# Twelve-sublayer decoder on one core: weight-product chunks of the first stage dealt anew over its batches, second raw weight load issued later

## Chip, cores and metric

The kernel runs on one core of one Trainium2 chip. What is measured is the device time of one execution in microseconds (us), the median of several runs. Inputs are float32 and all work on the chip is float32.

## What is computed

Twelve sublayers act in turn on x of shape (4, 256, 256): each is x = layernorm(x + f(x)). Three of them matter here; the rest is unchanged.

```python
# sublayer 0, four batches: attention over the 16 heads of each token
qkv = x @ w_qkv.T + b_qkv                 # (4, 256, 3, 16 heads, 16)
attn = softmax(q @ k^T / 4)               # 16 x 16 per token
o = attn @ v                              # regrouped across tokens, then @ w_out.T + b_out

# sublayers 7 and 10: latent cross-attention; what touches the weights:
q_hk  = (hidden_q @ Wq.T)                 # H = 16 heads, K = 128
q_big = einsum('bshk,hkq->bshq', q_hk, w_kc_q)      # 192
q_r   = einsum('bshq,hqr->bhsr', q_big, W_qr)       # 64 (sublayer 10 rotates q_big first)
k_r   = einsum('bld,hdr->bhlr', kv_rope, W_kr)
ctx_lat = einsum('bhsd,hkd->bshk', ctx_c, w_kc_kv)
out   = ctx_lat @ Wo.T
```

Products of the weights alone (W_qr with W_kr, w_kc_kv with Wo, w_kc_q with Wq) do not depend on x. The kernel forms them once, during sublayer 0, and stores them in DRAM for sublayers 7 and 10.

## The kernel before

Each sublayer is a stage of its own with hand-written instruction streams for TensorE (PE), ScalarE (ACT), VectorE (DVE), GpSimd (POOL) and SyncE (SP), and a barrier at its end. The change touches the first stage alone, `head_attention`, which ends 233 us into the span.

**The stage's own work.** It walks over 4 batches i of 256 tokens, in two tiles t = 0 and 1 of 128 tokens. PE turns x (L462) and projects it (L3261, L3262); ACT copies xT (L444) and q, k, v (L3302) out of PSUM. The 16x16 scores of every token and the weighted sums of the values are products and sums on DVE and POOL: POOL multiplies for 9 heads (L3229), DVE for 7 (L3363), DVE sums both (L3371) and does the softmax (L3377 to L3385), with the exponential on ACT (L3308). SP writes o of each tile to a DRAM scratch called regroup (L3202) and reads a batch back as `regrouped` (L3207). PE turns it, ACT copies it (`oT`, L3328), PE multiplies it with the output weights (L453), and DVE adds and normalises (L367 to L394).

**Order.** DVE's `tail(i)` is: scores of (i, t=1), values of (i, 0), softmax end of (i, 1), the addition for batch i-1 (L367), scores of (i+1, 0), values of (i, 1). PE's `tail(i)` is: fold "a", `finish(i-1)` (turn regrouped, multiply out), `head(i+1)` (turn x, project t=0, fold "b", project t=1, fold "c"), fold "d". A fold named "b" or "c" inside `head(i+1)` carries the number i, so "b0" and "c0" stand in the head of batch 1. ACT's `tail(i)` is: exps(i, 1), fold "a", oT of i-1, then xT and the four takes of batch i+1, with exps(i+1, 0) and fold "b" after the first two and fold "c" after the last. The take of v for (i+1, 1) waits for DVE's values of (i, 1).

**The folds.** The products of the weights are cut into chunks, each a few matmuls into one of 4 PSUM banks (`Folds.RING`) and one copy by ACT (L3119). Sublayer 7 has 14: 0 to 3 QR (L3042), 4 to 7 OUT (L3049), 8 and 9 MID (L3067), 10 to 13 Q (L3074). Sublayer 10 has 24: 0 to 3 QR, 4 to 7 OUT, 8 to 23 BIG (L3091). MID needs QR, Q needs MID; before chunks 8 and 10 of sublayer 7 PE waits until ACT has copied every chunk before them, and chunk k always waits for the copy of chunk k-4. The dictionary `parts` says which chunks lie in which fold.

**Raw weights.** SP loads sublayer 7's raw weights when the kernel starts. After the fold "a1" ACT issues the store of sublayer 7's result (L3126, 2 MB) and then the load of sublayer 10's raw weights into the same space (L3028, 6 MB; L3029, 2 MB). After "d3" ACT issues the three stores of sublayer 10's result (L3129 to L3131). PE waits for the load before chunk 0 of sublayer 10; SP waits for all stores at the end of the stage.

Of the kernel before, what the change touches and what calls it, by code (L numbers as in the profile page):

```python
# [321 lines left out]
def shaped(ap, dims):  # L322
    if len(dims) < 2:
        return ap
    names = "abcdef"[:len(dims)]
    return ap.rearrange(f"p ({' '.join(names)}) -> p {' '.join(names)}", **dict(zip(names[1:], dims[1:])))
# [10 lines left out]
def start(pg, eng, n):  # L337

    eng.wait_ge(pg.inputs_loaded, pg.INPUT_LOADS)
    eng.wait_ge(pg.loaded[n], 16 * LOADS[n])  # L340
# [2796 lines left out]
def batches_apart(eng, head, tail, finish):  # L3137

    head(0)
    for i in range(B):  # L3140
        tail(i, i + 1 < B, i > 0)
    finish(B - 1)


def head_attention(pg, n):
# [7 lines left out]
    with Scope(nc, f"s{n}") as ctx:  # L3153
# [22 lines left out]
        w, wo = pg.w(n, "w", KD, 3 * D), pg.w(n, "wo", KD, D)  # L3176
        turn_bank, y_bank = pg.bank[2], pg.bank[4]
        folds = Folds(pg, ctx, [pg.bank[3], *pg.bank[5:8]])
        parts = {"a0": (7, range(0, 4)), "b0": (7, range(4, 8)), "c0": (7, range(8, 10)), "a1": (7, range(10, 14)),
                 "c1": (10, range(0, 4)), "a2": (10, range(4, 8)), "b2": (10, range(8, 12)), "c2": (10, range(12, 16)),  # L3180
                 "a3": (10, range(16, 20)), "d3": (10, range(20, 24))}
        folding = lambda at: at in parts and parts[at][0] in folds.layers

        def operands(stage, t, mine):
# [27 lines left out]
        with nc.Block() as block:  # L3212
            prefetch(pg, block, n, regroup_rows)

            @block.gpsimd
            def _(pool):
                start(pg, pool, n)

                def multiply(stage, i, t):
                    if stage == 0:  # L3220

                        acc.wait_emptied(pool, i, 1 + 2 * t)
                    else:
                        acc.wait_emptied(pool, i, 2 + 2 * t)
                        pool.wait_ge(probs_ready.sem, probs_ready.at(i, t + 1))

                    pool.wait_ge(summed[stage].sem, summed[stage].at(i, 2 * t))
                    in0, in1 = operands(stage, t, shares["pool"])
                    nc.gpsimd.tensor_tensor(pool_products[:, stage, :, :, :], in0, in1, ALU.mult)\  # L3229
                        .then_inc(pool_ready[stage].sem, 1)  # L3230

                def head(i):
                    body.stage_first(pool)
                    multiply(0, i, 0)

                def tail(i, more, before):
                    if more:
                        body.stage_next(pool, i)
                    multiply(0, i, 1)
                    multiply(1, i, 0)  # L3240
                    if more:
                        multiply(0, i + 1, 0)
                    if before:
                        body.roots(pool, i - 1)
                    multiply(1, i, 1)
                batches(pool, head, tail, lambda i: body.roots(pool, i))
# [45 lines left out]
            @block.scalar  # L3292
            def _(act):
                start(pg, act, n)
                acc.empty.give(act)
                turned_taken.give(act)

                def take(i, k, dst):
                    acc.wait_full(act, i, k)
                    width = dst.shape[-1] * (dst.shape[1] if len(dst.shape) == 3 else 1)  # L3300
                    src = acc.bank(k)[:, 0:width]
                    nc.scalar.activation(dst, shaped(src, (2, D)) if len(dst.shape) == 3 else src, ACT.Copy)\  # L3302
                        .then_inc(acc.empty.sem, 1)

                def exps(i, t):
                    act.wait_ge(shifted.sem, shifted.at(i, t + 1))

                    nc.scalar.activation(scores[:, t, :, :], scores[:, t, :, :], ACT.Exp, scale=1.0 / 16)\  # L3308
                        .then_inc(exps_ready.sem, 1)

                def head(i, before=None):
                    body.take_xT(act, i)
                    for t in range(T):
                        if before is not None:

                            act.wait_ge(summed[0].sem, summed[0].at(before, 2 * t + 2))
                        take(i, 1 + 2 * t, qkv[:, t, 0:2, :])
                        if before is not None:

                            act.wait_ge(summed[1].sem, summed[1].at(before, 2 * t + 2))  # L3320
                        take(i, 2 + 2 * t, qkv[:, t, 2, :])
                        if t == 0:
                            exps(i, 0)
                        fold("bc"[t], i - 1)

                def finish(i):
                    act.wait_ge(turned.sem, turned.at(i, 1))
                    nc.scalar.activation(oT[:], shaped(turn_bank[:], (KD, S)), ACT.Copy).then_inc(turned_taken.sem, 1)  # L3328

                def fold(at, i):  # L3330
                    if folding(f"{at}{i}"):
                        folds.scalar(act, *parts[f"{at}{i}"])
                    if at == "a" and i == 1 and 7 in folds.layers:
                        folds.store(act, 7)
                        if 10 in folds.layers:
                            folds.load(act, 10)
                    if at == "d" and i == B - 1 and 10 in folds.layers:
                        folds.store(act, 10)

                def tail(i, more, before):  # L3340
                    exps(i, 1)
                    fold("a", i)
                    if before:
                        finish(i - 1)
                    if more:
                        head(i + 1, before=i)
                    fold("d", i)
                batches_apart(act, head, tail, finish)
# [487 lines left out]
def prefetch(pg, block, n, more=None):  # L3836
# [17 lines left out]
    def _(sp):  # L3854
# [13 lines left out]
        if more:  # L3868
            more(sp)


BUILDERS = {1: small_xattn, 4: small_xattn, 0: head_attention, 7: lambda pg, n: latent_attention(pg, n, False),
            10: lambda pg, n: latent_attention(pg, n, True), 6: differential_attention, 3: decay_attention,
            8: modulated_ffn, 9: windowed_attention,
# [71 lines left out]
```

## Time and profile before

| | us |
|---|---|
| median of 3 runs | 2054.46 |
| lowest, highest | 2050.40, 2055.29 |
| the profiled execution | 2050.31 |
| its span, first to last instruction | 2048.4 |
| first stage within the span | 0 to 233 |
| DVE busy in 0 to 233 | 168 |
| PE busy in 0 to 233 | 135 |
| POOL busy in 0 to 233 | 113 |

The time is the span and 1.9 us around it. The stages follow each other with barriers between them, so what the first one gains or loses in length goes into the time. Within it no engine is busy throughout, and the question is which wait ends last at each point.

### The profile page before, as it was taken

The page shows a single profiled execution, that of the slowest core. Times are in us where ns is not written, and L with a number is a line of the kernel's source. Part 1 is how long each engine was busy: PE and PEld are TensorE (multiplying, and loading weights), DVE is VectorE, ACT ScalarE, POOL GpSimd, SP SyncE. Part 2 cuts the span into 40 slices and gives each one's busy share as a digit, 9 for nine tenths or more (in the row PEclk, how much of TensorE's full clock was granted, in tenths as well). Part 3 has the DMA queues.
Part 4 walks back from the last instruction along what each step waited for, and adds up shares of the span by engine and source line. Part 5 has one row for each costly group of instructions (what it writes and reads, how often), then busy time and mean ns, then how long its engine had stood idle before and what let it go on. Part 6 is the DMA issues. An engine that isn't in the chain of part 4 may idle for free. (4 is left out here: it accounts for less than half of the span.)

```text
span 2048.4 us, 24636 instructions
## 1 busy us (share of the span) xinstructions
PE 1601.3 (78%) x8584; PEld 1082.2 (53%) x8584; DVE 1019.6 (50%) x2519; ACT 495.2 (24%) x1038; POOL 538.3 (26%) x442
## 2 busy tenths in 40 slices
PE   4865478986887589699987859999588789888474
PEld 3644245654654356456655646655356456655353
DVE  4779573454447423356652436723147454545234
ACT  1111031312103122145542324420133210111021
POOL 4556134210002301111101221000363044334332
PEclk8667698996878689899998988999858699988687
DMA  6151503310014200200002000000200200000232
GB/s 257 21 205 44 221 1 127 102 64 16 0 47 204 73 29 24 72 3 1 1 1 97 0 16 1 2 1 0 108 0 2 87 16 1 0 0 0 86 106 90
DMA packets 42314, 108.94 MB, mean 53 GB/s; under 512 B 20369, under 2 KB 31969, under 8 KB 39585
## 3 DMA queue, kind: packets, MB, share of 16 engines
q1 hardware_dynamic: 34672, 71.80, 9.7%
q0 software_dynamic: 6704, 20.29, 2.9%
q10 hardware_dynamic: 832, 15.47, 1.8%
q8 instruction: 63, 1.03, 0.2%
q14 instruction: 43, 0.34, 0.1%
HBM read 78.09 MB, written 29.46 MB: 53 GB/s over the span
## 5 line engine op out<-in xcount | busy, mean ns | idle before, releaser
L899 PE MATMUL bank<-weights 32*128 32x512 f32 (+2 forms) x512 | 158.1, 610 | 11.1 <-DVE s_nmax L983 8.5
L964 ACT ACTIVATE weights<-bank 128x512 f32<-128x512 f32 (+2 forms) x256 | 122.0, 523 | 178.9 <-DVE bank L996 95.6
L912 PE MATMUL bank<-s_qm,weights 32*128 32x256 f32 (+2 forms) x1024 | 149.4, 389 | 8.1 <-ACT weights L964 7.9
L453 PE MATMUL bank<-weights,s_oT 128*128 128x256 f32 x384 | 101.9, 424 | 34.9 <-ACT s_oT L3804 15.7
L103 POOL TENSOR_TENSOR s_norm_root_t<-s_norm_root_t,const 128x2 f32<-128x2 f32 x36 | 27.2, 755 | 372.9 <-DVE s_norm_root_t L389 372.9
L669 POOL TENSOR_TENSOR s_probs<-s_probs,s_sums 128x512 f32<-128x512 f32 x64 | 66.5, 1050 | 209.7 <-DVE s_sums L688 209.7
L3517 PE MATMUL bank<-s_xT,weights 128*96 128x256 f32 x512 | 119.0, 387 | 0.7 <-ACT s_xT L444 0.7
L912 PEld LDWEIGHTS bank<-s_qm,weights 32*128 32x128 f32 x1024 | 106.2, 203 | 19.1 <-ACT weights L964 12.6
L980 DVE TENSOR_REDUCE s_nmax<-bank 128x2 f32<-128x512 f32 x128 | 82.5, 687 | 65.1 <-PE bank L899 64.0
L3479 POOL TENSOR_TENSOR s_rotated<-s_rotated,s_crossed 96x512 f32<-96x512 f32 x64 | 81.1, 1267 | 114.4 <-DVE s_crossed L3662 114.4
L453 PEld LDWEIGHTS bank<-weights,s_oT 128*128 128x128 f32 x384 | 78.9, 210 | 56.7 <-ACT s_oT L3804 17.9
L3517 PEld LDWEIGHTS bank<-s_xT,weights 128*96 128x96 f32 x512 | 82.6, 165 | 35.5 <-issue 9.2
L3660 DVE TENSOR_TENSOR s_rotated<-bank,weights 96x512 f32<-96x512 f32 x64 | 44.0, 687 | 103.5 <-PE bank L3517 103.5
L715 DVE TENSOR_REDUCE s_nmax<-bank 128x8 f32<-128x512 f32 x64 | 43.6, 681 | 93.1 <-PE bank L3562 91.4
L899 PEld LDWEIGHTS bank<-weights 32*128 32x128 f32 x512 | 54.1, 202 | 59.9 <-issue 24.0
L1700 PE MATMUL bank<-weights,s_xsT 128*128 x176 | 80.9, 603 | 0.6 <-ACT s_xsT L1751 0.6
L996 DVE TENSOR_TENSOR bank<-bank,weights 128x256 f32<-128x256 f32 (+1 forms) x128 | 50.9, 443 | 51.6 <-PE bank L912 51.4
L1887 POOL DMA_INDIRECT s_choices<-s_slot_y,s_slot_ids x46 | 44.1, 959 | 92.8 <-DVE s_slot_y L1882 92.8
L3229 POOL TENSOR_TENSOR s_pool_products<-s_qkv 128x2304 f32<-128x2304 f32 x8 | 50.3, 6288 | 67.4 <-ACT s_qkv L3302 67.4
L1979 PE MATMUL bank<-weights,s_xsT 128*128 x184 | 66.2, 484 | 0.7 <-ACT s_xsT L2037 0.6
L3600 ACT ACTIVATE s_qT<-bank 128x512 f32<-128x512 f32 x32 | 19.1, 597 | 196.6 <-PE bank L3529 172.3
L926 PE MATMUL bank<-weights 128*32 128x256 f32 (+2 forms) x1024 | 63.4, 368 | 0.4 <-ACT weights L964 0.4
(335 smaller groups left out, 3414.1 us busy)
## 6 DMA issues: line engine op xcount, KB each, us to landing
weights<-in_weights_dram SPq DMA_DIRECT2D x1, 8350.5 KB, 22.6
weights<-in_weights_dram SPq DMA_DIRECT2D x1, 7351.5 KB, 20.1
weights<-in_raw_dram SPq DMA_DIRECT2D x1, 6656.0 KB, 25.3
weights<-in_raw_dram ACTq DMA_DIRECT2D x1, 6144.0 KB, 22.2
weights<-s_slots SPq DMA_DIRECT2D x46, 129.0 KB, 3.2
s_slots<-s_zero POOLq DMA_DIRECT2D x2, 2944.0 KB, 16.9
weights<-in_weights_dram SPq DMA_DIRECT2D x1, 5046.5 KB, 15.7
weights<-in_weights_dram SPq DMA_DIRECT2D x1, 4819.0 KB, 15.2
```

The costliest lines, as they stand in the source:

```text
L453: last = self.nc.tensor.matmul(y[:, t, :], xT[:, k, t * P:(t + 1) * P], w[:, k, :], start=(k == 0), stop=(k == chunks - 1))
L669: self.nc.gpsimd.tensor_tensor(p, p, over(self.sums[:, m, :], 2, self.units[u]["keys"]), ALU.mult)\
L899: self.nc.tensor.matmul(bank[:, 0:2 * keys], self.qT[r:r + 32, p, Q, qt * P:(qt + 1) * P], self.kblk[r:r + 32, p, Q, :, (qt + 1) * P - key ...
L912: last = self.nc.tensor.matmul(bank[:, at:at + hi - lo], self.kone[r:r + 32, p, Q, s, kt * P:(kt + 1) * P], self.qm[r:r + 32, z % 2, s, lo ...
L926: last = self.nc.tensor.matmul(self.v_bank[32 * g:32 * g + 32, s * S + lo:s * S + hi], self.vaug[:, i % self.v_buffers, kt, 2 * (4 * Q + g ...
L964: self.nc.scalar.activation(self.probs[:, u % self.RING, 0:width], self.st_banks[u % len(self.st_banks)][:, 0:width], ACT.Exp).then_inc(se ...
L980: self.nc.vector.tensor_reduce(out, bank, AX, ALU.max).then_inc(self.maxed.sem, 1)
L996: self.nc.vector.tensor_tensor(near, near, mask, ALU.add).then_inc(self.masked.sem, 1)
L1700: last = nc.tensor.matmul(bank[:], xsT[:, j % 2, k, :], w[:, expert[0], k, h * HALF:(h + 1) * HALF], start=(k == 0), stop=(k == KD - 1))
L1979: last = nc.tensor.matmul(gu_bank(j)[:, 0:2 * HID], xsT[:, j % 2, k, :], wgu[:, expert, k, :], start=(k == 0), stop=(k == KD - 1))
L3479: nc.gpsimd.tensor_tensor(rotated[:, h % 4, :, :], rotated[:, h % 4, :, :], crossed[:, h % 2, :, :], ALU.add).then_inc(rotated_ready.sem, 1)
L3517: last = nc.tensor.matmul(ring[s % 4][0:CQ, half * S:(half + 1) * S], BIG[:, s, m, half * CQ:(half + 1) * CQ], body.xT[:, m, :], start=(m ...
```

## The change

The chunks are dealt out anew. Sublayer 7: 2 chunks in a0 where there were 4, then 2 to 5 in b0, 6 to 9 in c0, 10 to 13 in c1; fold a1 is empty. Sublayer 10: chunks 0 to 7 in c2, and 16 chunks, 8 to 23, in d3; c1 no longer holds any of it, and a2, b2 and a3 are empty. The store of sublayer 7's result and the load of sublayer 10's raw weights follow fold c1 in place of a1. The chunks themselves, their number and their order stay.

```diff
-        parts = {"a0": (7, range(0, 4)), "b0": (7, range(4, 8)), "c0": (7, range(8, 10)), "a1": (7, range(10, 14)),
-                 "c1": (10, range(0, 4)), "a2": (10, range(4, 8)), "b2": (10, range(8, 12)), "c2": (10, range(12, 16)),
-                 "a3": (10, range(16, 20)), "d3": (10, range(20, 24))}
+        parts = {"a0": (7, range(0, 2)), "b0": (7, range(2, 6)), "c0": (7, range(6, 10)), "c1": (7, range(10, 14)),
+                 "c2": (10, range(0, 8)), "d3": (10, range(8, 24))}
...
-                    if at == "a" and i == 1 and 7 in folds.layers:
+                    if at == "c" and i == 1 and 7 in folds.layers:
                         folds.store(act, 7)
                         if 10 in folds.layers:
                             folds.load(act, 10)
```

## Rows read from the trace of the kernel before

**Rows 1.** Timeline of DVE: start us, us, engine, line, operation, count, [idle before]
```profile
94.13 0.41 DVE L3383 TENSOR_REDUCE s_sums<-s_scores 128x16 f32<-128x256 f32 x1
107.45 0.69 DVE L367 SCALAR_TENSOR_TENSOR s_r<-x_all,bank 128x512 f32<-128x512 f32 x1 [12.16 <-PE bank L453]
114.44 2.02 DVE L3363 TENSOR_TENSOR s_own_products<-s_qkv 128x1792 f32<-128x1792 f32 x1 [4.18 <-ACT s_qkv L3302]
```

**Rows 2.** Timeline of PE: the folds MID and Q of sublayer 7
```profile
71.67 13.89 PE L3067 MATMUL bank<-weights 96*128 96x64 f32 x64 [7.55 <-ACT weights L3119]
86.33 13.89 PE L3074 MATMUL bank<-weights 128*128 128x64 f32 x64 [0.78 <-ACT weights L3119]
```

**Rows 3.** Timeline of ACT, batches 0 and 1
```profile
47.16 2.03 ACT L3119 ACTIVATE weights<-bank 96x512 f32<-96x512 f32 x4
77.27 0.38 ACT L3302 ACTIVATE s_qkv<-bank 128x256 f32<-128x256 f32 x1 [5.26 <-DVE s_o L3371]
102.84 0.60 ACT L3328 ACTIVATE s_oT<-bank 128x512 f32<-128x512 f32 x1 [1.99 <-issue]
```

**Rows 4.** Timeline of DVE where batches 1 and 3 start
```profile
55.88 2.02 DVE L3363 TENSOR_TENSOR s_own_products<-s_qkv 128x1792 f32<-128x1792 f32 x1 [0.30 <-ACT s_qkv L3302]
158.06 6.86 DVE L3363 TENSOR_TENSOR s_own_products<-s_qkv 128x1792 f32<-128x1792 f32 x1
```

**Rows 5.** Timeline of ACT and SP around the read-back of batch 1
```profile
137.45 2.13 ACT L3119 ACTIVATE weights<-bank 96x512 f32<-96x512 f32 x4
140.27 0.40 SPq L3207 DMA_DIRECT2D s_regrouped<-regroup  x1
146.66 0.42 ACT L3308 ACTIVATE s_scores<-s_scores 128x256 f32<-128x256 f32 x1 [7.08 <-DVE s_scores L3378]
```

**Rows 6.** DMA issues of the page: KB each, us from issue to landing
```profile
weights<-in_raw_dram ACTq DMA_DIRECT2D x1, 6144.0 KB, 22.2
folded<-weights ACTq DMA_DIRECT2D x1, 2048.0 KB, 7.3
regroup<-s_o SPq DMA_DIRECT2D x8, 128.0 KB, 3.0
s_regrouped<-regroup SPq DMA_DIRECT2D x4, 256.0 KB, 2.7
folded_qr<-weights ACTq DMA_DIRECT2D x1, 768.0 KB, 13.3
```

**Rows 7.** DMA queue, 100.5 to 128 us: packets, MB, share of 16 engines
```profile
q10 hardware_dynamic: 432, 10.49, 91.9%
```

**Rows 8.** DMA queues in 693.4 to 696 us, then in 698 to 700
```profile
q1 hardware_dynamic: 70, 0.87, 94.1%
...
q0 software_dynamic: 164, 0.67, 99.8%
```

**Rows 9.** Timeline of POOL: the issue at 691.35 meets a load, that at 1910.91 none
```profile
691.35 1.20 POOL L1490 DMA_DIRECT2D s_slots<-s_zero  x1
...
1910.91 1.62 POOL L1490 DMA_DIRECT2D s_slots<-s_zero  x1
```

**Rows 10.** DMA queue in 1912.9 to 1914 us
```profile
q0 software_dynamic: 66, 0.27, 75.0%
```

**Rows 11.** Busy time by stretch: PE, PEld, DVE, ACT, POOL, granted clock, DMA share, GB/s
```profile
86.50:100.00 13.50, 13.50 (x64) 13.50 (x65) 8.62 (x7) 2.21 (x4) 0.00 (x0) 0.50 0.09 11
157.90:160.70 2.80, 2.80 (x19) 2.77 (x18) 2.77 (x3) 0.38 (x1) 2.69 (x1) 1.00 0.03 9
197.00:198.00 1.00, 1.00 (x5) 1.00 (x5) 0.93 (x4) 0.49 (x1) 0.00 (x0) 0.50 0.00 0
199.00:200.00 1.00, 0.76 (x5) 0.46 (x3) 0.93 (x2) 0.69 (x2) 0.00 (x0) 1.00 0.60 71
```

**Rows 12.** Timeline of PE, end of the stage
```profile
192.14 3.78 PE L453 MATMUL bank<-weights,s_oT 128*128 128x256 f32 x8 [5.25 <-ACT s_oT L3328]
...
222.08 1.11 PE L462 MATMUL bank<-const,s_regrouped 128*128 128x128 f32 x4 [22.32 <-DMA s_regrouped<-regroup]
```

## The prediction, made blind

> **What bounds the kernel now.** I read the timeline of the first stage engine by engine (DVE first, then what ended its waits), then the DMA issues, then the queues' packets in short windows. All times below are on the old trace's clock. DVE has the most work in the stage and sets its pace from 55 to 216 us, with one exception. After the softmax of batch 1 it waits 12.2 us for the output product of batch 0 and 4.2 us for the projections of batch 2 [rows 1]: 16.4 us in one place. The cause is on PE. Its stream there is MID, 13.9 us, and straight behind it Q (fold a1), 13.9 us to 100.2; only then do `finish(0)` and `head(2)` follow [rows 2]. ACT then issues the store and two loads and copies oT at 102.84, having waited for nothing but those issues [rows 3]. At the end of the stage the order is DVE's last values (216 us), write of regroup, read-back, PE at 222.08 [rows 12]; the engines wait for that chain alone. The kernel's other stages are not touched, so the sum is one of this stage.
>
> **a0 is halved.** Two of four copies, half of 2.03 us, leave ACT ahead of xT of batch 1 [rows 3]: the projections come 1.0 us sooner. DVE had waited 0.30 us for them [rows 4]. POOL now starts its product before DVE's. Where that happened, DVE's product took 6.86 us instead of 2.02 [rows 4], but POOL's next product ends earlier and DVE's next shared step waits less. Followed, DVE is 1 us ahead at the end of values (0,1). I take 1 us, between -0.5 and 2.
>
> **b0** gets QR chunks 2 and 3 and loses OUT chunks 6 and 7, some microseconds on PE either way. The batch's t=1 projections then end near 66, and ACT first takes them after exps(1,0), at 71: hidden by 5 us.
>
> **c0 and a1.** Here lies the gain. MID now waits for the copies of chunks 6 and 7, which stand on ACT behind the take at 77.27 [rows 3]. With the 1 us of above: take over at 76.6, two copies of half a microsecond, MID from 77.7 to 91.6 at its old 13.9 us [rows 2], last copy to 92.2, exps(1,1) to 92.7. That exponential is queued behind c0 on ACT, and DVE wants it at 94.13 - 1 = 93.1 [rows 1]: 0.4 us of room, so no new stall, though a late MID would make one. a1 is empty, so PE turns batch 0's regrouped by 92.7 and ACT copies oT at 92.8 instead of 102.84 [rows 3]. Everything to the start of batch 2 follows as before. **Gain: 10.0 us**, between 8 and 12. The MID wait has replaced part of the Q wait; without it the gain could have been nearer 16.
>
> **c1.** Q runs after the t=1 projections of batch 2 (old end 118.9), 13.9 us, to 132.8. ACT's take that precedes the copies is at 137.2, so PE's part is hidden; four copies, 2.13 us, stand where four stood [rows 5].
>
> **Store and load move past c1.** ACT issues the store (2 MB) at 139.6 and the 6 MB load at 140.0. Before, both were issued near 101 and the queue had drained by 128. ACT itself has room for these 2 us: it next works at 146.66 [rows 5]. But SP issues the read-back of batch 1 at 140.27 [rows 5]. It used to have the DMA engines to itself: 256 KB, 2.7 us [rows 6]. Now it meets 2 MB already moving and 6 MB queued. PE's `finish(1)` waits for it, and behind that on PE is all of `head(3)`.
>
> No row shows this pair, so I bound it. The lower bound is 2.7 us, landing at 143. The upper is behind everything: 10.49 MB took 432 packets and filled 92% of 27.5 us [rows 7], so landing near 168. The nearest row is in a later stage. POOL issues its zero fill at 691.35 while an earlier load of SP is moving [rows 9]. Alone, the same sort of transfer had its first packets 2.2 us after issue [rows 9, 10]. Here, from 693.4 to 696, q1 moved 70 packets and q0 none; q0 had the engines by 698 [rows 8]. A later transfer of another queue stood still behind one that had begun, for about 3 us. Put on this case: at 10.49 MB in 0.92 x 27.5 = 25.3 us [rows 7] the store's 2.1 MB, moving from 140.5, end at 145.6; the load's 6.3 MB, 15.2 us more, at 160.8; the read behind it lands some 2 us later, at about **163**. Taking strict turns gives the same. The read is 16 rows of 1 KB on each of 16 engines, the others' packets are rows of 16 KB (0.63 us at the same rate) and 48 KB (1.9 us): 7 x 0.63 + 8 x 1.9 + 0.63 = 20.2 us from 141.2 on. I take 163, for the row is nearer to that end.
>
> The price: from landing to oT was 1.15 us [rows 12], from oT to DVE's first product of the next batch 114.44 - 102.84 = 11.6 us [rows 1, 3]. So 163 + 12.75 = 175.8, where DVE started at 158.06 [rows 4]. The first step of batch 3 then runs in batch 2's order, which costs 0.4 us more to the same point. **Loss: 18 us.** A read that lands by 145.7 costs nothing, for exps(2,1) holds oT back to 147.0 anyway [rows 5].
>
> **c2** (8 chunks): the load ends near 168, PE's t=1 projections of batch 3 near 181; no wait is left for it, and ACT's 8 copies (4.1 us) fit in its 7 us before exps(3,1). **a2, b2 and a3** disappear from an engine that waits there; they shorten ACT's way to oT by 1.5 us each, which is hidden.
>
> **d3** has 16 chunks of 4 matmul records instead of 4. Work in the clock: the Q fold was fully busy for 13.5 us and stayed at 0.50, which is 1.2 GHz; BIG behind the output product rose from 0.50 at 197 to 1.00 at 199, and at 1.00 its 16 records of one fold took 2.8 us [rows 11]. So two chunks at 1.35 and fourteen at 0.67: 12 us. They start behind the output product of batch 2, at 194.3, and end at 206.5. PE next works at 222 [rows 12]: hidden. Its stores are not quite. They were issued from 200.3 on, and the last landed 13.3 us after its issue at 201.2 [rows 6]; now the first is issued at 207 and the last byte moves at about 220.5. The last write of regroup (3.0 us [rows 6]) is issued at 216.3 and meets them. Between 0 and 3.3 us; by the same row as above **3 us**.
>
> **Sum.** -10 + 18 + 3 = **+11 us**. The profiled execution took 2050.31, the low end of the runs; it would become 2061. Against the median of 2054.46 it is 2065, and as the hidden steps are bounded only on the side of gain, I say **2064**.
>
> **Rivals.**
> *The read gets in* (faster). If the engines give the read-back its turns in small pieces, or many of its packets at a turn, it lands by 146: -10, +1 for projections that find PE's clock at 0.50 in batch 3 where other folds had kept it up, +1 at the end. **2046.5.** For it speaks that 256 KB is little beside 8 MB; against it, q0's missing packets [rows 8]. The Trainium skill, "DMA: Bandwidth & Descriptors", section "Queues, rings and completion order", is for it: each engine goes round robin between queue rows, switching at packets of typically 9 to 17 descriptors, so the read's 16 rows on an engine could pass in one turn. The trace disagrees for the pair it does show, where no packet of the later queue passed.
>
> *The read waits for the store alone.* It is issued 0.3 us after the load; if its descriptors still come ahead of the load's, it lands near 148.5, which costs 3 us. -10 + 3 + 3: **2050.**
>
> *d3 stays at 1.2 GHz* (slower, beside either). 16 x 1.34 = 21.5 us to 216, stores to 230, the last write behind them: 12 us at the end instead of 3, decisive as soon as BIG takes more than about 1 us a chunk. With the late read: **2073.** Against it, [rows 11].
>
> *The change doesn't bring its gain*: MID late enough to hold up exps(1,1). At 0.4 us of room some of that is inside my 8 to 12.
>
> **How the numbers follow.** Late read 0.48 (2064, by itself 2058 to 2069); read gets in 0.30 (2044 to 2050); store alone 0.17 (2046 to 2055); d3 at the low clock 0.05. Both signs hold much of the chance, so the range reaches over the first three: 2044 to 2068. About 0.3%, 6 us, is what a measurement of this kernel can tell from no change. Faster: 0.8 of the second case and a third of the third, 0.30. Slower: 0.9 of the first and most of the last, 0.47. The rest, 0.23, lies between.
>
> **What the new profile would show.** DVE's 12.2 us wait for L453 shrunk to 2 or 3 us; MID starting near 77.7, at 13.9 us; exps(1,1) without delay to DVE. Then the point that decides: `s_regrouped` to landing, 2.7 us three times and once over 20, with PE idle before L462 in batch 1's finish and DVE idle before L367 and L3363 of batch 3. With the read at under 6 us there I am wrong and the time is 2046. BIG in d3 at 0.67 us a chunk, and the last write of regroup at 3 or at 6 us, settle the rest. I would also be wrong if DVE and POOL, whose order at each batch decides 2 us, fell differently in several places.

## The result, and the profile after

| | before | after |
|---|---|---|
| median of 20 runs each, us | 2052.06 | 2062.46 |
| lowest, highest | 2047.84, 2060.73 | 2056.89, 2074.02 |
| the profiled execution | 2050.31 | 2062.48 |
| its span | 2048.4 | 2060.7 |
| end of the first stage in the span | 233.26 | 240.56 |

The changed kernel is slower by 0.5%: the ratio of the times is 1.005, with a 95% interval of 1.0037 to 1.0062. The end of the first stage is the moment at which SP issues the first weights of the next one. It moved by 7.3 us. The rest of the span, which the change does not touch, took 1815.1 us before and 1820.1 after. In the ten experiments, which do not touch it either, it took between 1815.1 and 1829.4, so the end of the stage is the sharper measure of the two, and I judge each mechanism by it. Lines of the changed kernel from L3180 on are one less than before: DVE's product, L3363 there, is L3362 here.

The timeline of DVE after, with the columns of [rows 1], where batches 1, 2 and 3 and the last addition start:

```profile
59.39 2.01 DVE L3362 TENSOR_TENSOR s_own_products<-s_qkv 128x1792 f32<-128x1792 f32 x1
...
92.64 0.41 DVE L3382 TENSOR_REDUCE s_sums<-s_scores 128x16 f32<-128x256 f32 x1
...
96.69 0.69 DVE L367 SCALAR_TENSOR_TENSOR s_r<-x_all,bank 128x512 f32<-128x512 f32 x1 [2.89 <-PE bank L453]
...
101.63 2.02 DVE L3362 TENSOR_TENSOR s_own_products<-s_qkv 128x1792 f32<-128x1792 f32 x1 [2.13 <-ACT s_qkv L3301]
...
158.34 0.69 DVE L367 SCALAR_TENSOR_TENSOR s_r<-x_all,bank 128x512 f32<-128x512 f32 x1 [15.79 <-PE bank L453]
...
163.28 2.02 DVE L3362 TENSOR_TENSOR s_own_products<-s_qkv 128x1792 f32<-128x1792 f32 x1 [2.14 <-ACT s_qkv L3301]
...
234.99 0.69 DVE L367 SCALAR_TENSOR_TENSOR s_r<-x_all,bank 128x512 f32<-128x512 f32 x1 [13.35 <-PE bank L453]
```

The wait of 12.16 us of [rows 1] is 2.89 now, and batch 2 starts at 101.63 instead of 114.44: 12.8 us sooner. Then a wait of 15.79 us stands where batch 1's addition is due, in a place where DVE had none before, and batch 3 starts at 163.28 instead of 158.06 [rows 4]: 5.2 us later. So between these two points the kernel lost 18.0 us.

PE's timeline after shows both halves. The first lines answer to [rows 2], the last to [rows 12]:

```profile
77.31 13.88 PE L3067 MATMUL bank<-weights 96*128 96x64 f32 x64 [4.99 <-ACT weights L3119]
...
90.99 1.06 PE L462 MATMUL bank<-const,s_regrouped 128*128 128x128 f32 x4
...
105.90 7.25 PE L3074 MATMUL bank<-weights 128*128 128x64 f32 x64
...
152.59 1.11 PE L462 MATMUL bank<-const,s_regrouped 128*128 128x128 f32 x4 [39.44 <-DMA s_regrouped<-regroup]
...
154.39 3.78 PE L453 MATMUL bank<-weights,s_oT 128*128 128x256 f32 x8 [0.69 <-ACT s_oT L3327]
...
198.64 11.48 PE L3091 MATMUL bank<-weights 128*128 128x192 f32 x64
...
229.57 1.11 PE L462 MATMUL bank<-const,s_regrouped 128*128 128x128 f32 x4 [19.45 <-DMA s_regrouped<-regroup]
```

Behind MID comes batch 0's `finish` at once, since Q has moved to 105.90. At 152.59 PE has waited 39.44 us for the read-back of batch 1. The timelines of ACT and SP show what was issued around that read:

```profile
126.80 0.35 ACTq L3126 DMA_DIRECT2D folded<-weights  x1
...
127.19 0.47 ACTq L3028 DMA_DIRECT2D weights<-in_raw_dram  x1
...
127.53 0.40 SPq L3206 DMA_DIRECT2D s_regrouped<-regroup  x1
...
127.69 1.03 ACTq L3029 DMA_DIRECT2D weights<-in_raw_dram  x1
```

The view of the tile s_regrouped has its four reads from issue to landing:

```profile
DMA to landing us min/median/max: 2.6/2.7/25.0
```

Three took about 2.7 us, as before [rows 6], and the one of batch 1 took 25.0. Last, the DMA queues' packets after, as in [rows 7] (q10 is ACT's queue, q1 is SP's), in the windows 127 to 131, 133 to 149 and 149 to 152.6 us:

```profile
q10 hardware_dynamic: 96, 1.57, 95.6%
...
q10 hardware_dynamic: 176, 6.55, 95.8%
q1 hardware_dynamic: 176, 0.18, 3.2%
...
q10 hardware_dynamic: 91, 1.49, 96.6%
q1 hardware_dynamic: 91, 0.07, 5.6%
```

In the first window, 96 rows of the 16 KB store passed and none of the read's 1 KB rows, though the read was issued at 127.53. From 133 on the counts are equal, 176 to 176 and 91 to 91: one row of one queue, then one row of the other. The read took 3% of the engines' time and waited for the other queue's 96%.

### The profile page after: what moved, and what is told of

It is laid out like the page before. It is cut to its first block and busy times, and to the rows that moved or that the text cites. A ratio compares the mean times of both kernels' runs of the same rounds, so it can differ in the third digit from the quotient of the medians.

```text
span 2060.7 us, 24636 instructions
## 1 busy us (share of the span) xinstructions
PE 1586.3 (77%) x8584; PEld 1065.9 (52%) x8584; DVE 1019.5 (49%) x2519; ACT 495.9 (24%) x1038; POOL 539.3 (26%) x442
```

## The experiments

Ten kernels. For each I give the end of its first stage beside the 233.26 before and the 240.56 of after; where it was timed for an interval, its median and ratio too. The others ran once, and their number is in the stage.

**1. The read first.** Is the late read-back the whole of the loss? The changed kernel, with store and load held until the read of batch 1 has landed.

```diff
                     if at == "c" and i == 1 and 7 in folds.layers:
+                        act.wait_ge(read_back.sem, read_back.at(1, 16))
                         folds.store(act, 7)
```

> The changed kernel, with ACT waiting for the landing of batch 1's read-back before it issues the store of sublayer 7's result and the raw load of sublayer 10. Theory (the read-back stood behind that store and load in the DMA engines): it lands 2.7 us after its issue instead of 25.0, PE's 39 us of idle before L462 shrink to some 20, DVE's 15.8 us before L367 in batch 1's addition vanish, exps(2,1) holds oT to 134.2, and the first stage ends near 222.7 in place of 240.6: 18 us under the changed kernel and 10 under the kernel before. The late load then lands near 157, before PE's fold c2 matters. Rival (the transfer is slow for itself, or PE and ACT are late for another reason): the read still takes over 20 us or the stage keeps its 240 us.

The median was 2044.48 us against 2050.87, ratio 0.9962 (0.9947 to 0.9977), and the stage ended at 222.09. Its PE timeline:

```profile
129.94 1.11 PE L462 MATMUL bank<-const,s_regrouped 128*128 128x128 f32 x4 [17.04 <-DMA s_regrouped<-regroup]
```

The turn comes 22.7 us sooner than at 152.59 and the stage ends 18.5 us sooner, at little more than the wait of one instruction. So the late read explains the loss, and what is left is the gain: 11.2 us in the stage, 6.4 in the median. The load, now issued 3.1 us later, made PE wait for chunk 0 of sublayer 10 and cost nothing: c2 is not on the path.

**2. The load after the read's issue.** Does the read lose because the load was issued before it? A new signal, raised when SP has issued a read-back, is waited for between store and load.

```diff
                 sp.dma_start(regrouped[:], regroup[i].rearrange("h (r c) d -> (h r) (c d)", c=NH)
                              .rearrange("(t p) d -> p t d", p=P)).then_inc(read_back.sem, 16)
+                sp.sem_inc(read_issued.sem, 1)
...
                         folds.store(act, 7)
+                        act.wait_ge(read_issued.sem, 2)
                         if 10 in folds.layers:
                             folds.load(act, 10)
```

> The changed kernel, with the raw load of sublayer 10 issued by ACT only once SP has issued the read-back; the 2 MB store stays ahead of it. Order at the engines: store, read, load. Theory 1 (first come, first served across queues): the read waits for the store alone and lands 7 to 8 us after its issue, which costs the stage 2 to 4 us against no wait, so it ends near 226. Theory 2 (the queues take strict turns, row by row, here 1 KB against 16 and then 48 KB): 7 rows beside the store and 9 beside the load, 7 x 0.63 + 8 x 1.9 + 0.6, so it lands over 20 us after its issue and the stage ends near 240 as in the changed kernel.

The stage ended at 242.31, no better than after (the read itself was issued 2.1 us later here). The timeline of ACT, SP and PE:

```profile
128.86 0.36 ACTq L3126 DMA_DIRECT2D folded<-weights  x1
...
129.58 0.40 SPq L3207 DMA_DIRECT2D s_regrouped<-regroup  x1
...
130.06 0.37 ACTq L3028 DMA_DIRECT2D weights<-in_raw_dram  x1
...
154.66 1.12 PE L462 MATMUL bank<-const,s_regrouped 128*128 128x128 f32 x4 [39.42 <-DMA s_regrouped<-regroup]
```

The read was issued 0.48 us ahead of the load and still took 25.0 us. The theory that the transfer issued first is served first falls. Turns between the queues hold: from 134 to 150 us, 160 packets of the load's queue and 160 of the read's passed.

**3. Both after the read's issue.** The same signal, waited for ahead of the store.

```diff
                     if at == "c" and i == 1 and 7 in folds.layers:
+                        act.wait_ge(read_issued.sem, 2)
                         folds.store(act, 7)
```

> The changed kernel, with both the store and the load issued by ACT once SP has issued the read-back, not when it has landed. Order: read, store, load, each 0.4 us apart. Theory 1 (first come, first served): the read lands 2.7 to 3.5 us after its issue and the stage ends near 222.7. Theory 2 (turns row by row): some 5 of its 16 rows an engine pass before the store begins to move, the other 11 take turns with rows of 16 KB and 48 KB, 8 x 0.63 + 3 x 1.9, so it lands some 12 us after its issue and the stage ends near 229.

The stage ended at 221.09. I had expected the store's rows to take turns with the read's, and was wrong: the read landed 3.1 us after its issue. Timelines of SP and ACT, then the queues from 128 to 130.5 us:

```profile
127.42 0.40 SPq L3207 DMA_DIRECT2D s_regrouped<-regroup  x1
...
127.90 0.36 ACTq L3126 DMA_DIRECT2D folded<-weights  x1
```

```profile
q10 hardware_dynamic: 24, 0.39, 36.7%
q1 hardware_dynamic: 272, 0.26, 34.2%
```

The read passed whole (0.26 MB) while 24 rows of the store did. It was not simply done before the store came: only from 129.5 on did the store's rows pass, and in the 1 us from there the same 24 of them and some 150 of the read's packets passed. A start of 0.48 us is enough when the engines are idle, and not enough (experiment 2) when they are at work on a store. The reading that fits runs 1 to 3 and the first window of after: an engine lets pass what it has already taken up (here at least the 8 rows of the store that fall on each engine, or the read's 16), and takes turns row by row with what comes after. That it is the engine which takes rows up in this way is inferred from the packets, not seen, and no run here shows how many rows it takes up.

**4. d3 alone.** What do the sixteen chunks at the end cost? The kernel before, with sublayer 10's chunks 8 to 23 in d3.

```diff
-                 "c1": (10, range(0, 4)), "a2": (10, range(4, 8)), "b2": (10, range(8, 12)), "c2": (10, range(12, 16)),
-                 "a3": (10, range(16, 20)), "d3": (10, range(20, 24))}
+                 "c1": (10, range(0, 4)), "a2": (10, range(4, 8)), "d3": (10, range(8, 24))}
```

> The kernel before, with one part of the change: BIG's 16 chunks all in fold d3 (c1 and a2 as before, b2, c2 and a3 empty). Theory: BIG takes 0.65 us a chunk once the clock has risen, about 11.5 us in all, hidden behind DVE; its three stores are issued some 7 to 10 us later than before and still move when the last tile of regroup is written, which then takes 5 us instead of 3.0. The first stage ends 2 us later than before, near 235. Rival (the last write does not feel the stores): 233.3, as before. Rival (BIG stays at 1.2 GHz): 21 us for the fold and an end 10 us later.

The stage ended at 234.68, 1.4 us later. Its PE timeline, and the view of the tile regroup:

```profile
193.19 10.83 PE L3091 MATMUL bank<-weights 128*128 128x192 f32 x64
```

```profile
DMA to landing us min/median/max: 2.5/3.0/5.4
```

BIG took 10.83 us and was hidden; the last write of regroup took 5.4 us where it had taken 3.0, beside the stores of the folded weights.

**5. The late load with the old dealing.** What is the late load worth without the gain? Sublayer 7 dealt as before, store and load after c1.

```diff
-        parts = {"a0": (7, range(0, 2)), "b0": (7, range(2, 6)), "c0": (7, range(6, 10)), "c1": (7, range(10, 14)),
+        parts = {"a0": (7, range(0, 4)), "b0": (7, range(4, 8)), "c0": (7, range(8, 10)), "a1": (7, range(10, 14)),
```

> The kernel before, with its dealing of sublayer 7's chunks (a0, b0, c0, a1), but the store and the raw load after fold c1, and sublayer 10's chunks in c2 and d3 as in the change: the late load without the gain of the new dealing. Theory: the 16.4 us of DVE's wait in batches 0 and 1 stay, the read-back of batch 1 (issued near 140) lands 25 us after its issue, DVE waits some 16 us before L367 of that batch, the last write takes 5 us. First stage: 233.3 + 18 + 2 = 253, some 13 us longer than in the changed kernel. Rival (the dealing itself, not the load, moves the read-back): 2.7 us to landing and an end at 235.

The stage ended at 251.25, close to what was expected, but by another route. Its DMA issues from 126 to 170 us, and the timelines of DVE and PE:

```profile
regroup<-s_o SPq DMA_DIRECT2D x2, 128.0 KB, 15.5
s_regrouped<-regroup SPq DMA_DIRECT2D x1, 256.0 KB, 2.7
```

```profile
160.23 2.02 DVE L3370 TENSOR_REDUCE s_o<-s_own_products 128x112 f32<-128x1792 f32 x1 [15.78 <-DMA regroup<-s_o]
...
162.97 1.11 PE L462 MATMUL bank<-const,s_regrouped 128*128 128x128 f32 x4 [49.29 <-DMA s_regrouped<-regroup]
```

ACT had no copies in c1 and so issued the store 0.1 us ahead of SP's write of tile (1,1). That write, 128 KB in short rows, took 28.1 us; the read behind it took its usual 2.7. The pair of transfers that collides is an accident of a few tenths of a microsecond, and the loss is of a like size, since both stand on the way to oT. Against after, whose load is as late, the old dealing costs 10.7 us at the end of the stage. Not all of it is the worth of the new dealing: where DVE normalises batch 0 (L394) the lag is 7.5 us (123.03 against 115.50), and the other 3.2 come in behind it, with a collision that is not the same one. The run shows a gain besides that belongs to the late issue and not to the dealing. DVE's two waits at batch 2 are 10.41 and 1.92 us where they were 12.16 and 4.18 [rows 1]: oT no longer stands behind ACT's three issues, and PE's projections of batch 2 took 1.98 us where they took 3.78.

**6. Smaller rows.** If the turns go row by row, the load's rows set the delay and not its bytes. The changed kernel, with the 6 MB load cut into six of 2048 columns (8 KB rows for 48 KB).

```diff
-        eng.dma_start(self.room[1][:, 0:at], self.pg.dram[f"raw{m}"][:, 0:at]).then_inc(self.raw_loaded[m], 16)
+        step = 2048 if m == 10 else at
+        for c in range(0, at, step):
+            eng.dma_start(self.room[1][:, c:min(c + step, at)], self.pg.dram[f"raw{m}"][:, c:min(c + step, at)])\
+                .then_inc(self.raw_loaded[m], 16)
```

> The changed kernel; the same 6 MB of raw weights are loaded at the same point, by six DMAs with rows of 8 KB in place of one with rows of 48 KB. Theory (after the rows that an engine has taken up, the two queues take turns row by row): the read-back waits for the store's 8 rows an engine, to some 5 us after its issue, then its 16 rows of 1 KB take turns with rows of 8 KB, 16 x 0.33 = 5.3 us; it lands 10 to 11 us after its issue instead of 25.0, and the stage ends near 226. Rival (the read waits until the other queue has nothing left, or the queues share by bytes): 25 us again and 240 (all bytes first), or under 8 us (bytes shared evenly).

The stage ended at 226.03, where I had expected 226. The PE timeline, the view of s_regrouped, and the queues from 134 to 136 us:

```profile
138.29 1.12 PE L462 MATMUL bank<-const,s_regrouped 128*128 128x128 f32 x4 [26.04 <-DMA s_regrouped<-regroup]
```

```profile
DMA to landing us min/median/max: 2.7/2.7/11.6
```

```profile
q10 hardware_dynamic: 101, 0.70, 84.5%
q1 hardware_dynamic: 107, 0.11, 15.4%
```

The same bytes, issued at the same place, and the read lands after 11.6 us instead of 25.0. Again it is about one row for one row, 101 to 107.

**7. MID earlier.** Can the rest of the wait before MID be had? Experiment 1 with chunks 6 and 7 in b0 in place of c0.

```diff
-        parts = {"a0": (7, range(0, 2)), "b0": (7, range(2, 6)), "c0": (7, range(6, 10)), "c1": (7, range(10, 14)),
+        parts = {"a0": (7, range(0, 2)), "b0": (7, range(2, 8)), "c0": (7, range(8, 10)), "c1": (7, range(10, 14)),
```

> As the kernel whose store and load wait for the read-back, but MID does not wait for ACT's take of the last values: OUT chunks 6 and 7 are back in b0 (a0 2, b0 6, c0 2 chunks). Theory (the rest of DVE's wait at batch 2, 2.9 us for L453 and 2.1 us for L3301, comes from MID standing behind two copies on ACT): MID starts near 71.5 instead of 77.4 and ends near 85.5, both waits vanish, and the stage ends 4 to 5 us sooner, near 217.5. Rival (DVE would wait for POOL or exps in its place, or ACT's two more copies in b0 delay the take for POOL): 220 to 222.

A miss: the stage ended at 223.80 and not at 217.5. The PE timeline:

```profile
69.12 3.68 PE L3049 MATMUL bank<-weights 128*64 128x256 f32 x16 [9.20 <-ACT weights L3119]
...
76.86 7.87 PE L3067 MATMUL bank<-weights 96*128 96x64 f32 x64
```

Six chunks in b0 do not fit the four banks: the last two waited 9.20 us for ACT's copies, and the projections of t=1 stand behind them on PE. MID started only 0.6 us sooner than in experiment 1 (77.42 there). What it did win came from the clock, for it followed the projections without a wait and took 7.87 us instead of 13.89; and that was lost again on batch 1's second tile, whose first product DVE started at 81.82 and not at 76.87.

**8. The same with a3.** Experiment 7 with four of BIG's chunks in a3 again, so that the stores of d3 go out sooner.

```diff
-                 "c2": (10, range(0, 8)), "d3": (10, range(8, 24))}
+                 "c2": (10, range(0, 8)), "a3": (10, range(8, 12)), "d3": (10, range(12, 24))}
```

> The version with MID early, the store and load behind the read-back, and four of BIG's chunks in a3, 12 in d3. Theory: the stores of sublayer 10's result are issued 2 to 3 us sooner, the last write of regroup takes 3 to 4 us instead of 5, the stage ends near 216; 24 us less than in the changed kernel and 17 less than before, near 2036. Rival (four copies in a3 push oT of batch 2 and with it d3 as far as they shorten it): 217.5, no gain from this part.

The median was 2043.43 against 2052.94, ratio 0.9954 (0.9937 to 0.9971); the stage ended at 220.61 where I had expected 216. The expectation still carried the miss of experiment 7. Against that run the stage is 3.2 us shorter. 2 us of it are a3's, the last write being back at 3.0 us from 4.9; the rest was there before a3 acts, since the read-back of batch 1 was issued at 126.81 and not at 128.10.

**9. Q alone moved.** The old dealing of a0, b0 and c0, so that MID runs where it ran, Q in c1, store and load after the read has landed, and four of BIG's chunks in a3.

```diff
-        parts = {"a0": (7, range(0, 4)), "b0": (7, range(4, 8)), "c0": (7, range(8, 10)), "a1": (7, range(10, 14)),
-                 "c1": (10, range(0, 4)), "a2": (10, range(4, 8)), "b2": (10, range(8, 12)), "c2": (10, range(12, 16)),
-                 "a3": (10, range(16, 20)), "d3": (10, range(20, 24))}
+        parts = {"a0": (7, range(0, 4)), "b0": (7, range(4, 8)), "c0": (7, range(8, 10)), "c1": (7, range(10, 14)),
+                 "c2": (10, range(0, 8)), "a3": (10, range(8, 12)), "d3": (10, range(12, 24))}
...
-                    if at == "a" and i == 1 and 7 in folds.layers:
+                    if at == "c" and i == 1 and 7 in folds.layers:
+                        act.wait_ge(read_back.sem, read_back.at(1, 16))
                         folds.store(act, 7)
```

> The kernel before with a0, b0 and c0 as they were; Q moved from a1 to c1, the store and the load behind the landing of batch 1's read-back, sublayer 10 in c2 (8), a3 (4) and d3 (12). MID is ready to run at 71.6 as before, since no chunk ahead of it waits for a copy that stands behind ACT's take. Theory (what the new dealing left of DVE's wait comes from MID behind the copies of chunks 6 and 7 in c0): MID ends near 85.5, exps(1,1) is held only by DVE at 86.5, DVE's 12.2 and 4.2 us of wait at batch 2 shrink to under 1 us together, the last write takes 3 us, and the first stage ends near 218: 16 us under the kernel before. Rival (another wait, POOL or the projections at 1.2 GHz, takes its place): 221 or more.

The median was 2036.37 against 2050.5, ratio 0.994 (0.9918 to 0.9961), and the stage ended at 214.52, 18.7 us sooner than before. This is the fastest kernel of the study. Its gain also holds the one seen in experiment 5, which the late issue brings by itself. Timelines of PE and DVE:

```profile
72.16 13.88 PE L3067 MATMUL bank<-weights 96*128 96x64 f32 x64 [7.56 <-ACT weights L3119]
...
87.99 3.78 PE L453 MATMUL bank<-weights,s_oT 128*128 128x256 f32 x8 [1.08 <-ACT s_oT L3327]
```

```profile
95.69 0.68 DVE L367 SCALAR_TENSOR_TENSOR s_r<-x_all,bank 128x512 f32<-128x512 f32 x1
```

MID ends at 86.0, near its old place [rows 2], `finish(0)` follows, and DVE's addition finds its operand ready: the wait of 12.16 us [rows 1] is gone.

**10. The end of d3 without the early dealing.** Experiment 1 with the a3 of experiment 8, to price that step by itself.

```diff
-                 "c2": (10, range(0, 8)), "d3": (10, range(8, 24))}
+                 "c2": (10, range(0, 8)), "a3": (10, range(8, 12)), "d3": (10, range(12, 24))}
```

> The kernel with the store and load behind the read-back (stage end 222.1, last write 5 us) with four BIG chunks moved from d3 to a3. Theory: the stores of sublayer 10 are issued some 2.5 us sooner, the last write of regroup takes 3 us, the stage ends 2 us sooner, near 220. Rival: 222, because the four copies delay oT of batch 2 by as much.

The stage ended at 221.09, against 222.09 in experiment 1, and the last write took 3.0 us instead of 5.0. The 2 us of the write show, the stage shows 1 of them: this trace's stage began some 0.5 us later (its first read-back was issued at 79.58, that of experiment 1 at 79.04), and the other half stays open. Its one time was 2037.92 us.

## Why the prediction was right

The forecast of 2064 was 1.5 us over the median and the likeliest case was the one that came. By its steps:

- **a0, 1 us.** The end of values (0,1) moved from 77.16 to 75.69, 1.5 us, of which 0.85 had already passed before the change acts (exps (0,1), which nothing moves, at 45.98 instead of 46.83). That leaves 0.6. POOL's product did start before DVE's, but it was DVE's small product of the softmax that stood behind it, 5.18 us for 0.43, and not that of 2.02 us; neither set the pace.
- **c0 and a1, 10.0 us.** MID ran from 77.31 to 91.2 (forecast 77.7 to 91.6), and ACT's timeline below has exps (1,1) at 91.72, ready 0.5 us before DVE took its sums at 92.64 (forecast 0.4). oT came at 92.08 (forecast 92.8). This was the finest point of the sum, and it held. The gain to the start of batch 2 was 12.8 us, 12 of it after the 0.85: 2 more than forecast, and the upper bound of 12 was reached. The term that was too small is the projections of batch 2, which I had taken at their old duration. Their four records took 1.99 us at a clock of 0.99 (98.05 to 100 us) where they had taken 3.78 at 0.50. It is not the dealing that sped them up, for with the old dealing and the late issue (experiment 5) they took 1.98 too, and with the old dealing and the early issue (experiment 4) 3.78. PE had waited 0.69 us for oT ahead of the output product in after and in experiment 5, and 2.42 in experiment 4; that this wait decides is not shown.

```profile
91.23 0.60 ACT L3119 ACTIVATE weights<-bank 128x512 f32<-128x512 f32 x1 [6.23 <-PE bank L3067]
91.72 0.41 ACT L3307 ACTIVATE s_scores<-s_scores 128x256 f32<-128x256 f32 x1
92.08 0.60 ACT L3327 ACTIVATE s_oT<-bank 128x512 f32<-128x512 f32 x1
```

- **"Without it the gain could have been nearer 16."** Experiment 9, in which MID starts early and only Q moves, agrees in size: there the second tile of batch 2 starts 17.4 us sooner than before (120.91 for 138.30), and the stage gains 18.7 us.
- **c1.** Hidden, as said. Q took 7.25 us and not 13.9 (below).
- **Store and load past c1, loss of 18 us.** Measured 18.0, and that it fits so well is luck in part, since two misses of 2 us cancel. The read took 25.0 us against a forecast of 22.7 from issue to landing; and from oT to DVE's first product of batch 3 it was 9.5 us (153.74 to 163.28) against 11.6, for the projections took 1.98 us here too. Of the two workings in the text, the one by turns is right in kind: 16 turns, one row of 1 KB for each row of the others. Its composition was a little off. I gave the read 7 turns beside the store's rows; the store's 8 rows per engine had all passed before the first turn (none of the read's rows by 132), and the 16 turns fell on 8 rows of 48 KB and 8 of 16 KB: 8 x 1.9 + 8 x 0.63 = 20.2 us from 132. The other working, "behind all that was issued before it", gave the same 163 and is wrong in kind, as experiments 2 and 6 show; that the two agreed was no proof of either.
- **"q0's missing packets" [rows 8].** I had read them as one queue standing behind another. They can as well be rows already taken up, but no experiment here used that queue, so this stays open. The argument for the lower end, "256 KB is little beside 8 MB", fell too. The Trainium skill, "DMA: Bandwidth & Descriptors", section "Queues, rings and completion order", has the engines go round between queues packet by packet; that two queues take turns agrees with the equal counts of 176 and 176. It puts 9 to 17 descriptors in a packet, by which the read's 16 rows would have passed in one or two turns. In after 16 turns were needed, and the measurement decides; only on idle engines (experiment 3) did the read pass whole.
- **c2, a2, b2 and a3.** Hidden. In experiment 1 even a load 3.1 us later cost nothing.
- **d3, 12 us on PE, 3 at the end.** PE took 11.48 us, the clock rising at about 200.5, in the second chunk, and the last write took 5.0 us instead of 3.0: 2 us where I had said 3. Experiment 4 has 1.4 us at the end of the stage and 2.4 on the write. The clock of BIG (the rival at 1.2 GHz) in the two stretches of after, with the columns of [rows 11]:

```profile
199.70:200.70 1.00, 1.00 (x6) 1.00 (x5) 1.00 (x2) 0.49 (x1) 0.00 (x0) 0.60 0.00 0
201.00:209.00 8.00, 8.00 (x52) 8.00 (x51) 6.87 (x12) 6.03 (x13) 2.37 (x2) 1.00 0.14 16
```

- **The sum.** In the stage -12.8 (0.85 of it from ahead of the change) + 18.0 + 2 = +7.2, and 7.3 were measured, where I had +11. The medians are 10.4 apart. So the closeness of 2064 has some luck in it: the gain was 2 to 3 us larger than forecast and the stores 1 us cheaper, and the medians differ by 3.1 us more than the stage does. The same is seen in experiments 1, 8 and 9, whose medians are 4.8, 3.1 and 4.6 us less ahead of before than their stages. What makes these 3 to 5 us was not followed up. It lies in no part of the program that changed. Every stage end is that of a single execution, and the one of the kernel before, at 2050.31, is 1.8 us under the median of its 20 runs.

The rivals: the read got in only where nothing was moving before it (experiment 3), the store alone does not hold it (experiment 2), and MID was not late.

## What to carry to other kernels

Before a large prefetch is moved, look up what small transfers will be issued while it runs, and who waits for them: a read of 256 KB that fed the critical chain took 25.0 us instead of 2.7 beside rows of 48 KB. Either hold the prefetch until the small one has landed (one wait, worth 18.5 us here), or issue it half a microsecond behind on idle engines, or cut its rows, since the delay goes by the rows' size (11.6 us with 8 KB). And where an engine's queue is reordered to take long work off the critical path, move only that work: moving Q alone gave 18.7 us of stage (experiment 9), moving chunks of QR and OUT with it, which puts two of ACT's copies ahead of MID, 12.2 (experiment 10, which differs in that alone).

## What the runs showed of the hardware that was not expected

**One row a turn, after what has been taken up.** The packet counts of the two queues are equal in after (176 and 176, 91 and 91) and in experiment 2 (160 and 160), and close in experiment 6 (101 and 107), at row sizes of 1, 8, 16 and 48 KB. A short-rowed write suffers more than the read did: 128 KB took 28.1 us in experiment 5 (219 and 219 packets from 134 to 150 us), and in the runs where it met the load without being waited for it took 14.2 us (after) to 18.3 (experiment 9).

**The clock during MID and Q.** MID, straight after PE had waited, stayed at 0.50 (1.2 GHz) for all of its 13.5 us although PE was busy throughout, while Q, a like stream of 64 matmul records of 64 columns, ran at 1.00 (2.4 GHz) right behind the projections and took 7.25 us instead of 13.89 [rows 2]. The windows of after:

```profile
77.50:91.00 13.50, 13.50 (x65) 13.50 (x66) 13.29 (x8) 0.60 (x1) 7.25 (x1) 0.50 0.11 25
...
106.00:113.00 7.00, 7.00 (x65) 7.00 (x63) 4.35 (x3) 0.00 (x0) 7.00 (x3) 1.00 0.00 0
```

In every run in which PE had waited just ahead of MID, MID took 13.9 us. In experiments 7 and 8 it followed the projections at 1.00 without a wait, but did not keep the clock to its end: it took 7.87 and 10.08 us. The windows of experiment 8, where the clock fell at about 82.1 with PE busy throughout:

```profile
78.20:82.00 3.80, 3.80 (x37) 3.80 (x35) 3.58 (x2) 0.52 (x2) 3.80 (x1) 1.00 0.37 87
...
82.50:88.00 5.50, 5.50 (x27) 5.50 (x27) 3.25 (x3) 0.00 (x0) 5.50 (x2) 0.50 0.00 0
```

So the time of MID or Q depends on what runs ahead of it, up to a factor of two, and the clock that such a stream starts with need not last. Why it fell there and not during Q stays open.
